# An attention, expert and router kernel: in 21 of the last FFN's 34 steps the router weights come by SBUF transfers instead of a matmul, and the gated product is written to PSUM

## The chip, the cores and the metric

The kernel runs on one core of a Trainium2 chip. The metric is device time in microseconds (us) of one execution. Rows of the trace are printed to 0.01 us. The engines are named as in the profile: PE multiplies matrices, DVE and POOL are vector engines, ACT computes functions and copies, and SP issues transfers.

## The reference, cut to what matters

Two layers of cross attention and FFN on x of shape (2, 512, 128). All that the change touches lies in the last FFN, a shared expert and 32 routed ones, of which each token uses 8:

```python
def _L1_ffn_ref(hidden_states, Wr, br, Wg_s, bg_s, Wu_s, bu_s, Wd_s, bd_s, Wg, bg, Wu, bu, Wd, bd):
    H, I, E, K = (128, 64, 32, 8)
    ...
    aff = jax.nn.sigmoid(jnp.dot(x, Wr) + br)
    top_v, top_i = jax.lax.top_k(aff, K)
    top_w = top_v / (jnp.sum(top_v, axis=-1, keepdims=True) + 1e-09)
    w_full = jnp.zeros((T, E)).at[jnp.arange(T)[:, None], top_i].set(top_w)
    shared = jnp.dot(silu(jnp.dot(x, Wg_s) + bg_s) * (jnp.dot(x, Wu_s) + bu_s), Wd_s) + bd_s
    gate = silu(jnp.einsum('th,ehi->eti', x, Wg) + bg[:, None, :])
    up = jnp.einsum('th,ehi->eti', x, Wu) + bu[:, None, :]
    down = jnp.einsum('eti,eih->eth', gate * up, Wd) + bd[:, None, :]
    routed = jnp.einsum('te,eth->th', w_full, down)
    return shared + routed
```

## The kernel before

The last FFN works with features on the 128 partitions and the 512 tokens of one batch half b along a row. Two experts of 64 hidden features fill the 128 partitions, so 32 experts make 16 pairs; with the shared expert as u = 0 there are 17 units u (`PAIRS`). The list `STEPS` holds 34 steps (u, b), one for each unit and half; unit u + 3 of half 0 stands next to unit u of half 1. Everything below is about one step k.

- PE, `gate_and_up(k)`: three matmuls (high and low parts of weights and input) into bank k % 2 for the gate, three into bank 2 + k % 2 for the up product (L2050, L2051, L2054). It starts when DVE has done `weighted(k - 2)` (`hh_ready`).
- PE, `router_weights(k)`: one matmul (L2065) spreads the two experts' router weights from `w3` over the 128 rows, into bank 5 - k % 2. Its stationary side is a 0/1 matrix that comes with the weights.
- ACT, `silu(k)` (L1349): gate to `sil`.
- DVE, `gated(k)` (L953): up plus bias, times `sil`, to `gu`.
- DVE, `weighted(k)` (L964): `gu` times the router weights in bank 5 - k % 2, to `hh`.
- ACT, `high_hidden(k)` (L1365): the high part of `hh`, to `hhi`.
- DVE, `low_hidden(k)` (L971): `hh` minus `hhi`, to `hlo`; both of its inputs are in SBUF.
- PE, `down(k)`: three matmuls (L2084, L2085, L2087) into bank 6 + b, issued after step k + 2's gate and up. The third waits for `hlo`.

From step 8 on, the order on each engine is the same in every step. PE: gate and up of k, router weights of k, down of k - 2. DVE: gated of k, low of k - 1, weighted of k. ACT: silu of k, high of k - 1. Step 33 is cut into halves, and steps 32 and 33 go down without the high and low parts.

The expert weights come as records: a transfer from HBM to `rec` (three places), then POOL's `split(n)` (L510 cast, L511 copy of the biases, L513 subtraction; the inputs are in SBUF) into one of five places. `split(n)` waits for the down product of unit n - 5, half 1. SP issues record n after `split(n - 3)`. SP's queue is in order: whatever stands behind a wait there waits too.

Of the kernel before, what the change touches and what calls it, by code (L numbers as in the profile page):

```python
# [49 lines left out]
PLAIN = 2  # L50
FOLDED = NSTEP - PLAIN
GW = 3 * P + P
REC = GW + 2
# [53 lines left out]

def build(nc, x_d, ctx2_d, mask_d, watt_d, pack_d, rows_d, gate_d, fc1_d, fc2_d, wout_d, wr_d, rec_d,
          bd_d, out_d):
    with ExitStack() as ctx:  # L110
# [37 lines left out]
        wout = sb("wout", [P, 2, D])  # L148
        wr = sb("wr", [P, E1])
        bd = sb("bd", [3 * E1, D])  # L150

# [26 lines left out]
        wrow = wrow.bitcast(BF16)  # L178
        screp, = lay(arena_c, ([P, T, E0, P // E0],))
        slrep, = lay(arena_c, ([P, T, P // E0, E0],))  # L180
        arena_d = sb("arena_d", [P, E0 * F0])
# [95 lines left out]
        lr_psum aff_ready wsel_ready wT_psum whi_ready w3_ready bd_ready rows_split rec_ready0 rec_ready1 rec_ready2 split_ready  # L277
        bias_ready gate_psum up_psum upw_psum sil_ready gu_ready hh_ready hhi_ready hlo_ready down_done yT_ready
        warm_done outT_psum out_ready stored dve_chain""".split()
# [31 lines left out]
        def spread_count(e):  # L311
            return laid_count(QUADS - 1 - (e + 1) % 2) + 16 * (e // 2 + 1)

        ROW_BANKS = (4, 0)

# [15 lines left out]
        def _(sp):  # L331
# [35 lines left out]
            for e in range(E0):  # L367
# [5 lines left out]
                sp.dma_start(slotb[:, e % LAID, :], own.broadcast_to([P // E0, E0, T * P])).then_inc(Z["laid%d" % (e % 2)], 16)  # L373
            for n in range(3, PAIRS):
                sp.wait_ge(Z["split_ready"], n - 2)
                sp.dma_start(rec[:, n % 3, :], rec_d[n]).then_inc(Z["rec_ready%d" % (n % 3)], 16)
            for n, (t0, t1) in enumerate(((0, TB), (TB, TB + 2), (TB + 2, T))):
# [6 lines left out]
        def _(pool):  # L384
# [78 lines left out]
            for b in range(B):  # L463
# [32 lines left out]
            pool.wait_ge(Z["ylo_ready"], 1)  # L496
            pool.wait_ge(L["few"], 48)
            pool.tensor_copy(bd3[:, :], bd[:, :]).then_inc(Z["bd_ready"], 1)
            pool.wait_ge(Z["bd_ready"], 1)
            pool.tensor_tensor(bd3[2 * E1:3 * E1, :], bd[2 * E1:3 * E1, :], f32(bd3[2 * E1:3 * E1, :]), ALU.subtract)\  # L500
                .then_inc(Z["bd_ready"], 1)
            pool.wait_ge(Z["bd_ready"], 2)


# [26 lines left out]
        def _(dve):  # L531
# [410 lines left out]
            def gated(k):  # L942
# [7 lines left out]
                if u == 0 and k >= 2:  # L950
                    dve.wait_ge(Z["hlo_ready"], k - 1)
                to = gu if u else hh
                dve.scalar_tensor_tensor(to[:, k % 2, :], bank[:, 2 + k % 2, :], bias[:, u % SPLITS, 1:2], sil[:, k % 2, :],  # L953
                                         ALU.add, ALU.mult).then_inc(Z["gu_ready" if u else "hh_ready"], 1)

            def weighted(k):

                if STEPS[k][0]:
                    n = sum(u > 0 for u, _ in STEPS[:k + 1])
                    dve.wait_ge(Z["upw_psum"], n)  # L960
                    dve.wait_ge(Z["gu_ready"], n)
                    if 2 <= k < POOL_LOWS + 2:
# [57 lines left out]
            def last_weighted(h):  # L1020

                k, cs = NSTEP - 1, slice(h * S // 2, (h + 1) * S // 2)
                n = sum(u > 0 for u, _ in STEPS)
                dve.wait_ge(Z["upw_psum"], n)
# [27 lines left out]
        def _(act):  # L1052
# [367 lines left out]
        def _(pe):  # L1420
# [352 lines left out]

            pe.wait_ge(L["few"], 48)
            for b in range(B):
# [178 lines left out]

            pe.wait_ge(L["few"], 48)
            tile = lambda b, i: slice((b * TB + i) * P, (b * TB + i + 1) * P)
# [100 lines left out]
            def router_weights(k):  # L2057

                u, b = STEPS[k]
                if u:  # L2060
                    if u == 1:
                        pe.wait_ge(Z["w3_ready"], 2 * (b + 1))
                    if k == 2:
# [198 lines left out]
```

## Time and profile before

| | |
|---|---|
| median of 3 runs | 235.39 us (235.15 to 235.62) |
| the profiled execution | 235.27 us, its span 233.5 us |
| granted TensorE clock, mean of the span | 1.000 of full speed (2.4 GHz) |
| PE busy | 217.6 us, 93% of the span |
| DVE busy | 167.3 us, 72% |
| ACT busy | 129.3 us, 55% |
| POOL busy | 89.4 us, 38% |

The span runs from the first to the last instruction of the profiled execution; 1.8 us of its time lie outside. Busy shares are means over stages with different limits. Two numbers of a PE row have to be told apart: the length of a matmul (about 0.39 us) is its passage through a pipeline, and the distance between two starts (about 0.23 us) is what one costs when they stand in a row. The same holds, less strongly, for DVE and ACT. The last FFN's steps take the time from about 146 us to the end.

### The profile page before, as it was taken

The numbers are of one execution on the slowest core, as the hardware profiler recorded it, in microseconds if no ns is written. First come the engines' busy times: TensorE is split into PE (matmuls) and PEld (weight loads), VectorE is DVE, ScalarE is ACT, GpSimd is POOL, SyncE is SP. The second block draws the span as 40 slices with busy tenths as digits, with TensorE's granted clock in tenths as the row PEclk, the third lists the DMA queues.
The fourth block names the chain that finished last, engine by engine and source line by source line (L and its number), as shares of the span: only waits on it lengthen the run. The fifth ranks groups of instructions, "written<-read, shape, count | busy, mean of one in ns | idle before, by whom it ended". The sixth has DMA issues, their size and how long they took to land.

```text
span 233.5 us, 3693 instructions
## 1 busy us (share of the span) xinstructions
PE 217.6 (93%) x1205; PEld 154.2 (66%) x1210; DVE 167.3 (72%) x424; ACT 129.3 (55%) x268; POOL 89.4 (38%) x134
## 2 busy tenths in 40 slices
PE   8979999999998778999999998998999999999994
PEld 2446544664456244787788966765888888888884
DVE  2689876670468777754341898888888889888875
ACT  2426657669732536752645675975555555546461
POOL 6225999020649800000592303242543355345000
PEclk9999999999999999999999999999999999999999
DMA  6416758300000000583043000000112211300002
GB/s 212 150 38 158 305 121 348 128 0 0 1 3 0 0 0 4 108 179 75 4 133 93 0 0 4 0 0 0 48 45 61 74 47 47 86 7 0 0 3 90
DMA packets 7448, 15.01 MB, mean 64 GB/s; under 512 B 1283, under 2 KB 2659, under 8 KB 7174
## 3 DMA queue, kind: packets, MB, share of 16 engines
q1 hardware_dynamic: 6598, 14.01, 20.7%
q10 hardware_dynamic: 832, 0.78, 1.1%
q8 instruction: 10, 0.16, 0.3%
q14 instruction: 8, 0.07, 0.1%
HBM read 10.78 MB, written 0.52 MB: 48 GB/s over the span
## 4 chain that ended last, share of the span: by engine, by line
PE 75%; DVE 14%; ACT 5%; issue 3%; POOL 1%; DVEq 0%; ACTq 0%; POOLq 0%
PE bank L2050 6%; PE bank L2054 6%; PE bank L2051 6%; PE bank L1422 5%; PE bank L1562 5%; PE bank L1548 5%; PE bank L1503 4%; PE bank L1906 3%; PE bank L1448 3%; PE bank L1893 3%; PE bank L2087 3%; DVE att L762 3%; PE bank L2065 3%; PE bank L2084 3%; PE bank L2085 3%
## 5 line engine op out<-in xcount | busy, mean ns | idle before, releaser
L1349 ACT ACTIVATE arena_d<-bank,bias 128x512 f32<-128x512 f32 x33 | 22.7, 687 | 29.2 <-PE bank L2054 29.2
L953 DVE SCALAR_TENSOR_TENSOR arena_d<-bank,bias,arena_d 128x512 f32<-128x512 f32 x33 | 24.7, 750 | 9.3 <-ACT arena_d L1349 9.3
L615 DVE TENSOR_REDUCE smax<-bank 128x3 f32<-128x462 f32 (+2 forms) x44 | 25.2, 620 | 8.4 <-PE bank L1503 8.3
L1146 ACT ACTIVATE arena_c<-bank 128x512 f32<-128x512 f32 x40 | 22.6, 598 | 10.2 <-PE bank L1562 5.4
L2050 PE MATMUL bank<-arena_b 128*128 128x512 f32 x68 | 27.0, 397 | 0.4 <-DVE arena_d L964 0.4
L2054 PE MATMUL bank<-arena_b 128*128 128x512 f32 x68 | 26.7, 392 | 0.0
L2051 PE MATMUL bank<-arena_b 128*128 128x512 f32 x68 | 26.6, 391 | 0.0
L510 POOL CAST arena_b<-rec 128x512 fp32r<-128x512 f32 x17 | 13.7, 803 | 28.3 <-PE bank L2087 28.2
L964 DVE TENSOR_TENSOR arena_d<-arena_d,bank 128x512 f32<-128x512 f32 x31 | 21.1, 681 | 0.7 <-PE bank L2065 0.3
L392 POOL TENSOR_TENSOR rstd<-vareps,neghalf 128x4 f32<-128x4 f32 x8 | 8.1, 1012 | 32.6 <-DVE vareps L557 24.8
L1365 ACT CAST arena_a<-arena_d 128x512 fp32r<-128x512 f32 x32 | 19.6, 612 | 1.7 <-DVE arena_d L964 1.6
L971 DVE TENSOR_TENSOR arena_a<-arena_d,arena_a 128x512 fp32r<-128x512 f32 x28 | 20.1, 719 | 0.1
L1503 PE MATMUL bank<-arena_a 96*128 96x462 f32 (+3 forms) x64 | 17.6, 354 | 0.6 <-DVE smax L615 0.4
L1548 PE MATMUL bank<-arena_a 100*128 100x512 f32 x40 | 17.4, 456 | 0.0
L513 POOL TENSOR_TENSOR arena_b<-rec,arena_b 128x384 fp32r<-128x384 f32 x17 | 16.3, 961 | 1.4
L1503 PEld LDWEIGHTS bank<-arena_a 96*128 96x128 f32 x64 | 11.3, 190 | 7.6 <-DVE smax L615 3.1
L2050 PEld LDWEIGHTS bank<-arena_b 128*128 128x128 f32 x68 | 12.8, 188 | 4.1 <-issue 0.8
L1428 PE MATMUL bank<-pack,onesb 128*128 128x512 bf16 x54 | 14.7, 378 | 0.3
L2054 PEld LDWEIGHTS bank<-arena_b 128*128 128x128 f32 x68 | 12.8, 188 | 3.1 <-DVE arena_b L918 0.4
L2051 PEld LDWEIGHTS bank<-arena_b 128*128 128x128 f32 x68 | 12.8, 188 | 2.6
L835 DVE SCALAR_TENSOR_TENSOR arena_e<-bank,wslot,arena_e 128x128 fp32r<-128x128 f32 x8 | 2.8, 351 | 14.5 <-ACT arena_e L1280 14.5
L2065 PE MATMUL bank<-arena_b 96*128 96x512 f32 x32 | 12.8, 399 | 0.3 <-ACT arena_b L1341 0.3
(265 smaller groups left out, 493.7 us busy)
## 6 DMA issues: line engine op xcount, KB each, us to landing
rec<-in_rec SPq DMA_DIRECT2D x17, 257.0 KB, 2.6
arena_d<-in_fc SPq DMA_DIRECT2D x1, 2048.0 KB, 9.2
fc<-in_fc SPq DMA_DIRECT2D x1, 2048.0 KB, 7.9
arena_c<-arena_c SPq DMA_DIRECT2D x8, 256.0 KB, 3.0
arena_a<-yhi SPq DMA_DIRECT2D x14, 64.0 KB, 2.0
x<-in_x SPq DMA_DIRECT2D x2, 256.0 KB, 4.2
arena_a<-ylo SPq DMA_DIRECT2D x7, 64.0 KB, 2.0
pack<-in_pack ACTq DMA_DIRECT2D x1, 382.0 KB, 5.5
```

The source lines that it names most:

```text
L615: dve.tensor_reduce(dst, src, AX.X, ALU.max).then_inc(Z["max_done"], 1)
L953: dve.scalar_tensor_tensor(to[:, k % 2, :], bank[:, 2 + k % 2, :], bias[:, u % SPLITS, 1:2], sil[:, k % 2, :], ALU.add, ALU.mult).then_inc ...
L964: dve.tensor_tensor(hh[:, k % 2, :], gu[:, k % 2, :], bank[:, 5 - k % 2, :], ALU.mult)\
L971: dve.tensor_tensor(hlo[:, k % 2, :], hh[:, k % 2, :], f32(hhi[:, k % 2, :]), ALU.subtract)\
L1146: act.activation(pT[:, n % RING, :], bank[:, 3 + n % 2, :], ACT.Exp, scale=float(DH) ** -0.5)\
L1349: act.activation(sil[:, k % 2, :], bank[:, k % 2, :], f, bias=bias[:, STEPS[k][0] % SPLITS, 0:1])\
L1503: return pe.matmul(to, qs[0:3 * QW, cc % QSLOTS, t * P:(t + 1) * P], ks[0:3 * QW, cc, k0:k1], start=True, stop=True)
L1548: pe.matmul(bank[:, 3 + n % 2, :], ks[0:KQ, cc, j * P:(j + 1) * P], qs[0:KQ, cc % QSLOTS, :], start=True, stop=True).then_inc(Z["score_psu ...
L2050: pe.matmul(d, whi[:, r, w], y3hi[:, cs], start=True, stop=False)
L2051: pe.matmul(d, wlo[:, r, w], y3hi[:, cs], start=False, stop=False)
L2054: ins = pe.matmul(d, whi[:, r, w], y3lo[:, cs], start=False, stop=True)
L2065: pe.matmul(bank[:, 5 - k % 2, :], whi[0:3 * E1, u % SPLITS, 3 * P:GW], w3[:, b * S:(b + 1) * S], start=True, stop=True).then_inc(Z["upw_p ...
```

## The change

- SP issues one more transfer at the start: `rself`, a 0/1 matrix of 96 x 256 in f32, 96 KB, from HBM, behind `bd`. POOL casts it to `rsel` before the first split.
- At steps 8 to 11 PE does one matmul more, `repeat(n)`, and ACT one copy more, `repeated(n)`, from PSUM to `wrep`. After these four, `wrep` holds the router weights of all 16 pairs for both halves, each expert's on eight partitions.
- For steps 12 to 32 (`SPREAD`) SP issues a transfer from SBUF to SBUF, `weights(k)`: 16 partitions of `wrep`, each written to eight partitions of one of six places in `wtok` (`WRING`). It waits for the copy, for the transfer two before it, and from step 18 on for `weighted(k - 6)` (`hh_ready`, k - 5). Records stand between these transfers in the same queue.
- At these 21 steps PE does no `router_weights`. `gated(k)` writes the bank 5 - k % 2 instead of `gu`, and `weighted(k)` multiplies that bank by `wtok`.
- Steps before 12 and step 33 are as before.

```diff
+REPEATS = tuple((8 + 2 * j + b, b, j) for j in range(2) for b in range(B))
+SPREAD = range(12, NSTEP - 1)
+WRING = 6
...
+        wrep, _, wtok = lay(arena_c, ([P, 2 * B, S], [P, 3 * T * E1], [P, WRING, S]))
...
+            sp.dma_start(rself[:, :, :], rsel_d).then_inc(L["few"], 16)
             sp.wait_ge(Z["cleared"], 1)
...
-            for n in range(3, PAIRS):
-                sp.wait_ge(Z["split_ready"], n - 2)
-                sp.dma_start(rec[:, n % 3, :], rec_d[n]).then_inc(Z["rec_ready%d" % (n % 3)], 16)
+
+            def records(n0, n1):
+                for n in range(n0, min(n1, PAIRS)):
+                    sp.wait_ge(Z["split_ready"], n - 2)
+                    sp.dma_start(rec[:, n % 3, :], rec_d[n]).then_inc(Z["rec_ready%d" % (n % 3)], 16)
+
+            def weights(k):
+                u, b = STEPS[k]
+                own = "laid%d" % ((k - SPREAD[0]) % 2)
+                tile, row = divmod(u - 1, E0)
+                sp.wait_ge(Z["sreps_ready"], B + [r[1:] for r in REPEATS].index((b, tile)) + 1)
+                if k - SPREAD[0] >= 2:
+                    sp.wait_ge(Z[own], weights_count(k - 2))
+                if k - SPREAD[0] >= WRING:
+                    sp.wait_ge(Z["hh_ready"], k - WRING + 1)
+                source = wrep[row:P:E0, 2 * tile + b, None, :]
+                sp.dma_start(wtok[:, k % WRING, :], source.broadcast_to([P // E0, E0, S])).then_inc(Z[own], 16)
+
+            last = 3
+            for k in SPREAD:
+                records(last, (k + 4) // 2 + 1)
+                last = (k + 4) // 2 + 1
+                weights(k)
+            records(last, PAIRS)
...
+            pool.tensor_copy(rsel[:, :, :], rself[:, :, :]).then_inc(Z["bd_ready"], 1)
+            pool.wait_ge(Z["bd_ready"], 3)
...
-                to = gu if u else hh
-                dve.scalar_tensor_tensor(to[:, k % 2, :], bank[:, 2 + k % 2, :], bias[:, u % SPLITS, 1:2], sil[:, k % 2, :],
+                to = bank[:, 5 - k % 2, :] if k in SPREAD else (gu if u else hh)[:, k % 2, :]
+                dve.scalar_tensor_tensor(to, bank[:, 2 + k % 2, :], bias[:, u % SPLITS, 1:2], sil[:, k % 2, :],
...
-                    dve.wait_ge(Z["upw_psum"], n)
                     dve.wait_ge(Z["gu_ready"], n)
+                    if k in SPREAD:
+                        dve.wait_ge(Z["laid%d" % ((k - SPREAD[0]) % 2)], weights_count(k))
+                        weights = wtok[:, k % WRING, :]
...
-                    dve.tensor_tensor(hh[:, k % 2, :], gu[:, k % 2, :], bank[:, 5 - k % 2, :], ALU.mult)\
+                    dve.tensor_tensor(hh[:, k % 2, :], weights, bank[:, 5 - k % 2, :], ALU.mult)\
...
+            def repeated(n):
+
+                _, b, tile = REPEATS[n]
+                act.wait_ge(Z["rep_psum"], n + 1)
+                act.copy(wrep[:, 2 * tile + b, :], bank[:, 5 - REPEATS[n][0] % 2, :]).then_inc(Z["sreps_ready"], 1)
+
             for k in range(8, NSTEP - 1):
+                if k in (r[0] for r in REPEATS):
+                    repeated(k - REPEATS[0][0])
...
-                if u:
+                if u and k not in SPREAD:
...
+            def repeat(n):
+
+                k, b, tile = REPEATS[n]
+                pe.wait_ge(Z["bd_ready"], 3)
+                pe.wait_ge(Z["hh_ready"], k - 1)
+                pe.matmul(bank[:, 5 - k % 2, :], rsel[:, tile, :], w3[:, b * S:(b + 1) * S], start=True, stop=True)\
+                    .then_inc(Z["rep_psum"], 1)
```

Two places show how instructions move. First PE, from the gate and up matmuls of a step past 12 to those of the next. Before, where L2065 is the router weights' matmul:

```order
L2050 MATMUL bank<-arena_b 128x512
L2051 MATMUL bank<-arena_b 128x512
L2054 MATMUL bank<-arena_b 128x512
L2065 MATMUL bank<-arena_b 128x512
L2084 MATMUL bank<-arena_a,arena_b 128x512
L2085 MATMUL bank<-arena_a,arena_b 128x512
L2087 MATMUL bank<-arena_a,arena_b 128x512
```

Now, in the changed program (its L2100 to L2104 are gate and up, L2144 to L2147 the down product):

```order
L2100 MATMUL bank<-arena_b 128x512
L2101 MATMUL bank<-arena_b 128x512
L2104 MATMUL bank<-arena_b 128x512
L2144 MATMUL bank<-arena_a,arena_b 128x512
L2145 MATMUL bank<-arena_a,arena_b 128x512
L2147 MATMUL bank<-arena_a,arena_b 128x512
```

A step has nine matmuls in place of ten; the down product follows the up product at once.

Second, SP's queue in the changed program, behind the transfers of the first FFN (L392 is a record, L404 one of `weights(k)`; `arena_c` holds `wrep` and `wtok`):

```order
L392 DMA rec<-in_rec 128x514 [waits split_ready] x6
L404 DMA arena_c<-arena_c 128x1x512 [waits sreps_ready] x2
L392 DMA rec<-in_rec 128x514 [waits split_ready]
L404 DMA arena_c<-arena_c 128x1x512 [waits laid0,sreps_ready]
L404 DMA arena_c<-arena_c 128x1x512 [waits laid1,sreps_ready]
L392 DMA rec<-in_rec 128x514 [waits split_ready]
L404 DMA arena_c<-arena_c 128x1x512 [waits laid0,sreps_ready]
L404 DMA arena_c<-arena_c 128x1x512 [waits laid1,sreps_ready]
L392 DMA rec<-in_rec 128x514 [waits split_ready]
L404 DMA arena_c<-arena_c 128x1x512 [waits hh_ready,laid0,sreps_ready]
```

Before, fourteen records stood there with nothing between them. Now records 3 to 8 come first, then two transfers of weights and one record in turn.

## Rows read from the trace of the kernel before

**Rows 1.** The page, parts 1 and 2: the whole span.

```profile
PE 217.6 (93%) x1205; PEld 154.2 (66%) x1210; DVE 167.3 (72%) x424; ACT 129.3 (55%) x268; POOL 89.4 (38%) x134
...
PEclk9999999999999999999999999999999999999999
```

**Rows 2.** A stage table (length, each engine's busy us, clock, DMA share, GB/s); waits there.

```profile
177.00:225.30 48.30, 48.30 (x213) 39.65 (x212) 41.51 (x64) 25.34 (x42) 18.14 (x27) 1.00 0.13 33
```

```profile
DVE arena_d L953 <- ACT arena_d L1349: 7.1, 20, 0.6
```

**Rows 3.** Timeline of PE (start, length): steps 8, 16, 17 and 32.

```profile
167.90 0.39 PE L2050 MATMUL bank<-arena_b 128*128 128x512 f32 x1
...
186.25 0.39 PE L2050 MATMUL bank<-arena_b 128*128 128x512 f32 x1
...
187.61 0.40 PE L2065 MATMUL bank<-arena_b 96*128 96x512 f32 x1
...
188.31 0.39 PE L2087 MATMUL bank<-arena_a,arena_b 128*128 128x512 f32 x1
188.54 0.39 PE L2050 MATMUL bank<-arena_b 128*128 128x512 f32 x1
...
222.97 0.39 PE L2050 MATMUL bank<-arena_b 128*128 128x512 f32 x1
```

**Rows 4.** Timeline of DVE: one ordinary step, and two after a delay.

```profile
187.91 0.75 DVE L953 SCALAR_TENSOR_TENSOR arena_d<-bank,bias,arena_d 128x512 f32<-128x512 f32 x1 [0.35 <-ACT arena_d L1349]
188.58 0.68 DVE L971 TENSOR_TENSOR arena_a<-arena_d,arena_a 128x512 fp32r<-128x512 f32 x1
189.18 0.68 DVE L964 TENSOR_TENSOR arena_d<-arena_d,bank 128x512 f32<-128x512 f32 x1
...
192.22 0.67 DVE L964 TENSOR_TENSOR arena_d<-arena_d,bank 128x512 f32<-128x512 f32 x1
192.81 0.74 DVE L953 SCALAR_TENSOR_TENSOR arena_d<-bank,bias,arena_d 128x512 f32<-128x512 f32 x1
193.58 0.69 DVE L971 TENSOR_TENSOR arena_a<-arena_d,arena_a 128x512 fp32r<-128x512 f32 x1
194.19 0.68 DVE L964 TENSOR_TENSOR arena_d<-arena_d,bank 128x512 f32<-128x512 f32 x1
194.81 0.75 DVE L953 SCALAR_TENSOR_TENSOR arena_d<-bank,bias,arena_d 128x512 f32<-128x512 f32 x1
```

**Rows 5.** ACT: silu and cast in the timeline; a copy out of PSUM by form.

```profile
187.19 0.69 ACT L1349 ACTIVATE arena_d<-bank,bias 128x512 f32<-128x512 f32 x1 [1.10 <-PE bank L2054]
...
192.92 0.62 ACT L1365 CAST arena_a<-arena_d 128x512 fp32r<-128x512 f32 x1 [0.46 <-DVE arena_d L964]
```

```profile
L1070 ACT COPY xnT<-bank 128x512 f32<-128x512 f32 x2 | 1.2, 586 | 0.6 <-PE bank L1422 0.6
```

**Rows 6.** Timeline of POOL and DVE where a split meets `low_hidden`.

```profile
186.55 0.89 POOL L510 CAST arena_b<-rec 128x512 fp32r<-128x512 f32 x1 [2.46 <-PE bank L2087]
...
191.14 0.61 POOL L510 CAST arena_b<-rec 128x512 fp32r<-128x512 f32 x1 [2.62 <-PE bank L2087]
191.16 1.13 DVE L971 TENSOR_TENSOR arena_a<-arena_d,arena_a 128x512 fp32r<-128x512 f32 x1
```

**Rows 7.** Transfers: landing of L373 and of L376 (records); the stage of L373.

```profile
L373 SPq DMA_DIRECT2D arena_c<-arena_c x8: 528/528/607, 94.4 to 106.5; - x8
...
DMA to landing us min/median/max: 2.9/3.0/3.6
```

```profile
DMA to landing us min/median/max: 2.5/2.6/2.8
```

```profile
94.00:107.00 13.00, 12.90 (x89) 10.26 (x88) 8.95 (x17) 7.90 (x23) 0.00 (x0) 1.00 0.65 141
```

**Rows 8.** Timelines of POOL and SP where the new cast and load fall.

```profile
129.85 1.01 POOL L392 TENSOR_TENSOR rstd<-vareps,neghalf 128x4 f32<-128x4 f32 x1 [5.98 <-DVE vareps L867]
```

```profile
5.50 0.89 SPq L343 DMA_DIRECT2D rows<-in_rows  x3
14.24 0.61 SPq L353 DMA_DIRECT2D arena_a<-yhi  x1
```

More of the change, by code:

```diff
@@ L105, with build @@
 FIRST = PACK["vmask"][0]
-def build(nc, x_d, ctx2_d, mask_d, watt_d, pack_d, rows_d, gate_d, fc1_d, fc2_d, wout_d, wr_d, rec_d,
+def build(nc, x_d, ctx2_d, mask_d, watt_d, pack_d, rows_d, gate_d, fc1_d, fc2_d, wout_d, wr_d, rsel_d, rec_d,
           bd_d, out_d):
@@ L149, in build @@
         wr = sb("wr", [P, E1])
+        rself = sb("rself", [3 * E1, 2, P])
+        rsel = sb("rsel", [3 * E1, 2, P], F32R)
         bd = sb("bd", [3 * E1, D])
@@ L277, in build @@
         lr_psum aff_ready wsel_ready wT_psum whi_ready w3_ready bd_ready rows_split rec_ready0 rec_ready1 rec_ready2 split_ready
-        bias_ready gate_psum up_psum upw_psum sil_ready gu_ready hh_ready hhi_ready hlo_ready down_done yT_ready
+        bias_ready rep_psum gate_psum up_psum upw_psum sil_ready gu_ready hh_ready hhi_ready hlo_ready down_done yT_ready
         warm_done outT_psum out_ready stored dve_chain""".split()
@@ L312, in spread_count, with weights_count, turned_count @@
             return laid_count(QUADS - 1 - (e + 1) % 2) + 16 * (e // 2 + 1)
+        def weights_count(k):
+            j = k - SPREAD[0]
+            return spread_count(E0 - 2 + j % 2) + 16 * (j // 2 + 1)
+        def turned_count(k):
+            return sum(u > 0 and j not in SPREAD for j, (u, _) in enumerate(STEPS[:k + 1]))
         ROW_BANKS = (4, 0)
@@ L496, in _ @@
             pool.wait_ge(Z["ylo_ready"], 1)
-            pool.wait_ge(L["few"], 48)
+            pool.wait_ge(L["few"], 64)
             pool.tensor_copy(bd3[:, :], bd[:, :]).then_inc(Z["bd_ready"], 1)
@@ L959, in weighted @@
                     n = sum(u > 0 for u, _ in STEPS[:k + 1])
-                    dve.wait_ge(Z["upw_psum"], n)
                     dve.wait_ge(Z["gu_ready"], n)
+                    if k in SPREAD:
+                        dve.wait_ge(Z["laid%d" % ((k - SPREAD[0]) % 2)], weights_count(k))
+                        weights = wtok[:, k % WRING, :]
+                    else:
+                        dve.wait_ge(Z["upw_psum"], turned_count(k))
+                        weights = gu[:, k % 2, :]
                     if 2 <= k < POOL_LOWS + 2:
                         dve.wait_ge(Z["hlo_ready"], k - 1)
-                    dve.tensor_tensor(hh[:, k % 2, :], gu[:, k % 2, :], bank[:, 5 - k % 2, :], ALU.mult)\
+                    dve.tensor_tensor(hh[:, k % 2, :], weights, bank[:, 5 - k % 2, :], ALU.mult)\
                         .then_inc(Z["hh_ready"], 1)
@@ L1023, in last_weighted @@
                 n = sum(u > 0 for u, _ in STEPS)
-                dve.wait_ge(Z["upw_psum"], n)
+                dve.wait_ge(Z["upw_psum"], turned_count(k))
                 dve.wait_ge(Z["gu_ready"], n + h)
@@ L1772, in _ @@
             score_rows(1)
-            pe.wait_ge(L["few"], 48)
+            pe.wait_ge(L["few"], 64)
             for b in range(B):
@@ L1953, in _ @@
             pe.wait_ge(Z["centred_ready"], 1)
-            pe.wait_ge(L["few"], 48)
+            pe.wait_ge(L["few"], 64)
             tile = lambda b, i: slice((b * TB + i) * P, (b * TB + i + 1) * P)
@@ L2059, in router_weights @@
                 u, b = STEPS[k]
-                if u:
+                if u and k not in SPREAD:
                     if u == 1:
                         pe.wait_ge(Z["w3_ready"], 2 * (b + 1))
+                    if k in (r[0] for r in REPEATS):
+                        pe.wait_ge(Z["sreps_ready"], B + k - REPEATS[0][0] + 1)
                     if k == 2:
@@ L2159, in _ @@
                     router_weights(k)
+                if k in (r[0] for r in REPEATS):
+                    repeat(k - REPEATS[0][0])
                 gate_and_up(k)
@@ L2223 @@
     parts = {**consts, **vectors}
+    rsel = np.zeros((3 * E1, 2, P), np.float32)
+    for part in range(2):
+        rsel[part * E1 + 16 * (row[:, None] * 0 + np.arange(2)[None, :]) + 2 * (row % E0)[:, None] + (row // 64)[:, None],
+             np.arange(2)[None, :], row[:, None]] = 1
     rec = np.zeros((PAIRS, P, REC), np.float32)
@@ L2250 @@
         "wr": i["L1_ffn_Wr"],
+        "rsel": rsel,
         "rec": rec,
```

## The prediction

> **What bounds the kernel now.** I read the page's busy shares first. PE is busy for 93% of the span, at full granted clock in all 40 slices [rows 1]. A mean over stages doesn't tell what one stage is worth, so the stage table for steps 12 to 32 came next: PE fills all of its 48.30 us, DVE 41.51, ACT 25.34, POOL 18.14 [rows 2]. Then the waits of that stage: DVE waits for silu 20 times, 7.1 us in all, 0.34 us in an ordinary step [rows 2, 4]. So DVE, the next busiest engine, follows PE's pace.
>
> The timeline gives that pace. Step 8 starts at 167.90 and step 32 at 222.97: 24 steps of 2.295 us [rows 3]. A step has ten matmuls, each 0.229 us from start to start. From a step's start at 186.25, silu starts 0.94 later, gated 1.66, low 2.33, weighted 2.93, and weighted ends at 3.61 (189.86) [rows 3 to 5]. PE needs it two steps on, at 4.59, so there are 0.98 us of margin. PE waits for nobody here, and a matmul taken from every step is a matmul of time, until another engine's loop becomes longer than nine matmuls: 2.065 us.
>
> **The change part by part.**
>
> Removed: 21 matmuls of steps 12 to 32 on PE: 21 x 0.229 = 4.82 us.
>
> Added on PE: the repeats of steps 8 to 11, the same size: 4 x 0.229 = 0.92 us. Net -17 matmuls, -3.90 us.
>
> Added on ACT: four copies out of PSUM at 0.59 us [rows 5]. The repeat goes first in its step, so its copy can start about 0.5 after the step's start, as silu starts 0.49 after the start of its third matmul (0.94 less two starts), and end at 1.1; silu comes at 0.94 + 0.23 = 1.17. PE's router weights in the same bank stand 1.6 after the step's start and find the copy done. Cost nothing; if the copy ended late it would shift one silu, inside a margin of 0.98.
>
> Added on SP and POOL early: the load of 96 KB is issued where SP then sits idle until 14.24, the rows it pushes back by some 0.6 us are used much later [rows 8]. The cast on POOL (96 x 256) is below the 0.61 of a 128 x 512 cast [rows 6], and POOL sits idle for 5.98 us after the five splits, before the rstd that others wait for [rows 8]. Cost nothing; without that cover it would be 0.6.
>
> DVE: same count, other places. Can it keep 2.065? After a delay it runs without waiting for PE. There weighted to weighted is 194.19 - 192.22 = 1.97 us, gated to gated 2.00 [rows 4]. Even this holds a wait: low (193.58) follows gated by 0.77 because ACT's cast ends at 193.54 [rows 5]. DVE alone needs 0.67 + 0.60 + 0.59 = 1.86 (187.91 to 188.58 to 189.18, and 192.22 to 192.81) [rows 4]. So DVE's loop is 1.86 and the loop through the cast 1.98; both fit into 2.065, the longer with 0.08 to spare.
>
> The unknown is gated's write to PSUM; DVE writes no bank in the trace of before. Below, it could gain a little, which would be worth nothing with PE in front. Reading a bank costs DVE nothing against SBUF: weighted 0.68 with a bank, low 0.68 without [rows 4]. Gated itself, three operands and one bank, takes 0.75. I take the distance between those forms, +0.07, as the price of another PSUM operand: DVE's loop 1.93, still hidden. At the other end stands a second pass over the 512 elements, +0.60, as long as one more instruction [rows 4]. It is free up to 2.065 - 1.86 = 0.20. Weighted's new input `wtok` takes the place of `gu`, SBUF for SBUF: nothing.
>
> SP's transfers: `weights(k)` has the shape in bytes of L373 in the first FFN (16 source partitions, 2 KB rows, 256 KB), which landed in 2.9 to 3.6 us [rows 7]. There the 16 engines had a share of 0.65 at 141 GB/s, 217 GB/s if full: 1.2 us for 256 KB. Records move 33 GB/s at a share of 0.13: 254 GB/s, 1.0 us each [rows 2, 7]. Two steps carry two transfers of weights and one record, 3.5 us of 4.13. Two of weights in flight give one per 1.5 to 1.8 us, 2.0 to 2.3 with the record between. The first is issued when the copy of step 8 is done, near 169.0. The last, 20 later, is wanted at 178.0 + 20 x 2.065 + 2.93 = 222.2 (step 12 starts four steps of 2.52 after 167.90). That holds while (222.2 - 169.0 - 3.0) / 20 = 2.5 us suffice for each. Six places mean that one is issued five steps, 10 us, ahead. What stands behind a wait in SP's queue is records: record n waits for split(n - 3) and is used three splits, 12 us, later, and lands in 2.6. All hidden.
>
> What gets tight is the margin. It falls from 0.98 to 4.13 - 3.61 = 0.52. And POOL comes nearer. Its cast started 0.53 after the down product's third matmul (186.55, against 188.31 less a step) [rows 3, 6], 0.26 after low. That matmul now starts 8 x 0.229 = 1.84 into the step, the cast at 2.36, low at 2.33. In the one case where the cast came first, by 0.02, low took 1.13 instead of 0.68 [rows 6]. The Trainium skill, SBUF — State Buffer, section Who interferes with whom, states that a DVE instruction with two SBUF inputs and a GpSimd instruction that reads SBUF lock each other out, whichever starts first; the trace agrees (1.13 against 0.68).
>
> If the cast wins each time, low loses up to 0.45 every second step. But two loops of 1.98 leave 0.17 of 4.13, so DVE falls behind, low arrives later in the cast and waits less; the two balance where low waits 0.17, 0.3 us late, and weighted ends at about 3.61 + 0.3 + 0.2 = 4.1, just in time. Only delays on top reach PE. In the trace of before, low at 191.16 was already 0.29 late (2.62 after 188.54) and lost 0.45 more: 0.74 against a margin of 0.52 is 0.2. One or two such cases: 0.3 us.
>
> Sum, from the profiled execution's 235.27: -4.82 + 0.92 + 0.3 = 231.7. The median of the runs shown, 235.39, is 0.12 above the profiled execution: 231.8.
>
> **The rivals.**
>
> PE keeps the pace, 231.8, 231.1 to 232.4: 62%. Both loops fit, with numbers from a stretch in which DVE really ran alone. Against: 0.08 us of room is little.
>
> DVE and POOL set the pace: 20%. If low loses 0.45 in every second step and the lag does not shorten it (say because PE is held and POOL's start moves with it), two steps take 2 x 1.98 + 0.45 = 4.41 instead of 4.59: 10.5 x 0.18 = 1.9 us won, 0.9 of it given back to the repeats, 234.4. Around it lies everything from 232.4 to 234.9. The Trainium skill, SBUF — State Buffer, section Who interferes with whom, says that the one that comes first keeps the shared port for its whole instruction: with POOL first every time, that would give these 234.4.
>
> The write to PSUM is slow, and the kernel slower: 6%. It decides from a loop of 2.295 + 0.92 / 21 = 2.34 on, that is an extra 0.48 on gated. At the far bound, 0.60, the loop is 2.46: 21 x 0.165 + 0.92 = 4.4 us more, 239.8. For it: no row shows such a write. Against: banks are read at full pace.
>
> The weights land late: 4%. From 2.5 us a transfer on, DVE waits for `wtok`; from 2.7 on, 20 x 0.2 us eat the gain, and the kernel is slower. At 3.0 it would be 241. The stage of L373 had nothing else to move, so the mix with records is not shown; but the bound of 2.3 is well inside.
>
> The change is made and nothing is gained, 235.4 within what can be told apart: 5%, as a part of the two before (an extra of 0.43 to 0.48, or 2.7 us a transfer), or PE slower by something else in the same stage. More gained than 4.3 us: 3%.
>
> **How the numbers follow.** The time is that of the first case. The range leaves out the upper end of the second case, no change and slower, and the last 3%: 231.1 to 234.4. The likeliest case alone is 231.1 to 232.4. About 0.2%, 0.5 us, can be told from no change here. Faster: 62 + 20 + 3 = 85%. Same: 5%. Slower: 6 + 4 = 10%.
>
> **What would show each step.** Starts of PE's first gate matmul 2.06 to 2.08 us apart from step 12 on, and 2.52 in steps 8 to 11. PE without idle in the stage, DVE's idle before gated down from 0.34 to about 0.1. Gated 0.75 to 0.82 long. Low near 0.68, with 0.8 to 1.1 in some steps where POOL's cast starts within 0.5 of it. No wait of weighted for a transfer, transfers of weights landing in 3 to 4.5 us. Rows of the copies at steps 8 to 11 ending before silu. Wrong would be the forecast if gated were over 0.95 long, if weighted waited for transfers, or if every second low were over 1 us with PE waiting for weighted.

## The result, and the profile after

| | before | changed |
|---|---|---|
| median of 4 runs each | 235.50 us (235.15 to 235.95) | 232.57 us (232.18 to 232.80) |
| the profiled execution | 235.27 us, span 233.5 us | 232.80 us, span 231.0 us |
| granted TensorE clock, mean of the span | 1.000 | 1.000 |

The ratio is 0.9881, with an interval from 0.9867 to 0.9894: the changed kernel is 2.9 us faster, where 3.6 were forecast. It is inside the range of 231.1 to 234.4, but past the end of the likeliest case (232.4) and just inside the case in which DVE and POOL set the pace.

The page of the changed kernel, parts 1 and 2, answers to [rows 1]:

```profile
PE 213.9 (93%) x1188; PEld 149.5 (65%) x1193; DVE 168.7 (73%) x424; ACT 133.8 (58%) x272; POOL 91.1 (39%) x135
...
PEclk9999999999999999999999999999999999999999
```

PE has 17 matmuls less, as the change says, and the clock is full as before. The page alone doesn't show what was missed. The stage table does (columns as in [rows 2]); its first row is steps 12 to 32, its second the 14 steps 16 to 29 within them:

```profile
177.97:222.33 44.36, 44.36 (x190) 34.62 (x189) 43.43 (x64) 27.16 (x42) 19.42 (x27) 1.00 0.54 140
186.14:216.20 30.06, 30.06 (x127) 22.83 (x127) 29.80 (x43) 18.36 (x29) 15.08 (x21) 1.00 0.62 158
```

The 21 steps took 44.36 us, against 48.19 before (step 12 at 177.08, step 33 at 225.27). PE still reads as busy throughout, but so does DVE now: 29.80 of 30.06 in the second row. A matmul that waits is longer in these rows, so PE's busy time doesn't tell who sets the pace; the starts of a step's first matmul do. They are 2.04 us apart in steps 12 to 15 and 30 to 32. In steps 16 to 29 they are 2.11 and 2.17 to 2.19 apart in turn, 2.147 on average (30.06 / 14). The waits between 178 and 222 us name the cause (engine, line and what it waited for; us, times, longest):

```profile
POOL arena_b L547 <- PE bank L2147: 19.1, 9, 3.1
...
PEld bank L2100 <- DVE arena_d L1006: 2.2, 7, 0.3
```

Before, DVE waited 20 times for silu, 7.1 us [rows 2]. Now PE's weight load waits seven times for weighted (L1006), once in every second step from 16 to 29, and DVE's wait for silu has come down to 0.3 us (the end of the second row below). DVE's groups, steps 12 to 32 and their edges (count, busy us, mean ns, idle before):

```profile
L1013 DVE TENSOR_TENSOR arena_a<-arena_d,arena_a 128x512 fp32r<-128x512 f32 x23 | 18.4, 801 | 0.3
L990 DVE SCALAR_TENSOR_TENSOR bank<-bank,bias,arena_d 128x512 f32<-128x512 f32 x21 | 15.8, 752 | 0.6 <-ACT arena_d L1391 0.3
L1006 DVE TENSOR_TENSOR arena_d<-arena_c,bank 128x512 f32<-128x512 f32 x20 | 13.6, 679 | 0.0
```

Gated (L990), now writing a bank, takes 0.752 us on average, and was 0.75 before [rows 4]. Weighted (L1006) is at 0.68. Low (L1013) has a mean of 0.80, where all lows but one took 0.68 to 0.71 before, and this mean hides two kinds of step. The timeline of one pair of them, all engines, with PE's other matmuls and DVE's gated and weighted left out:

```profile
207.60 0.40 PE L2100 MATMUL bank<-arena_b 128*128 128x512 f32 x1
207.90 0.61 POOL L547 CAST arena_b<-rec 128x512 fp32r<-128x512 f32 x1 [2.00 <-PE bank L2147]
208.03 1.03 DVE L1013 TENSOR_TENSOR arena_a<-arena_d,arena_a 128x512 fp32r<-128x512 f32 x1
...
209.18 1.01 POOL L550 TENSOR_TENSOR arena_b<-rec,arena_b 128x384 fp32r<-128x384 f32 x1
...
209.71 0.19 PEld L2100 LDWEIGHTS bank<-arena_b 128*128 128x128 f32 x1 [0.32 <-DVE arena_d L1006]
209.71 0.50 PE L2100 MATMUL bank<-arena_b 128*128 128x512 f32 x1
210.34 0.69 DVE L1013 TENSOR_TENSOR arena_a<-arena_d,arena_a 128x512 fp32r<-128x512 f32 x1
...
211.90 0.40 PE L2100 MATMUL bank<-arena_b 128*128 128x512 f32 x1
212.20 0.61 POOL L547 CAST arena_b<-rec 128x512 fp32r<-128x512 f32 x1 [2.00 <-PE bank L2147]
```

POOL's cast starts 0.13 us before low, which then takes 1.03; in the next step no instruction of POOL is running when low starts (the subtraction has ended at 210.19), and low takes 0.69. The pair is 211.90 - 207.60 = 4.30 us, where PE alone needs 4.08. The next cast comes 4.30 after the last, and so the meeting repeats.

**The account.** Steps 8 to 11 took 10.19 us against 9.18, +1.01. Steps 12 to 32 took 44.36 against 48.19, -3.83. Step 8 starts at 167.78 against 167.90, -0.12 (a difference with no meaning: over the profiles of this study step 8 starts anywhere from 167.64 to 168.27). From step 33 on nothing changed. The sum is -2.94, and DVE's last instruction starts 2.94 earlier (227.45 against 230.39), which is also what the medians say. The two spans differ by 2.5 only, because in this execution SP issued the last output transfer 0.87 us behind the one before it, against 0.38 in the kernel before and at most 0.39 in every other profile of this study; here the first of them also took 3.1 us to land, against 2.0. Why is open.

### The profile page after: what moved, and what is told of

Its sections match the earlier page's. It is cut to its first block, busy times and chain, and to the rows that moved or that the text cites. A ratio compares the mean times of both kernels' runs of the same rounds, so it can differ in the third digit from the quotient of the medians.

```text
span 231.0 us, 3709 instructions
## 1 busy us (share of the span) xinstructions
PE 213.9 (93%) x1188; PEld 149.5 (65%) x1193; DVE 168.7 (73%) x424; ACT 133.8 (58%) x272; POOL 91.1 (39%) x135
## 4 chain that ended last, share of the span: by engine, by line
PE 72%; DVE 16%; ACT 5%; issue 3%; DMA 1%; POOL 1%; DVEq 0%; ACTq 0%; POOLq 0%
PE bank L2100 7%; PE bank L2104 6%; PE bank L2101 6%; PE bank L1472 6%; PE bank L1612 5%; PE bank L1598 5%; PE bank L1553 4%; PE bank L1956 3%; PE bank L1943 3%; PE bank L2147 3%; DVE att L799 3%; PE bank L2144 3%; PE bank L2145 3%; PE bank L1966 2%; DVE smax L652 2%
## 5 line engine op out<-in xcount | busy, mean ns | idle before, releaser
L2100 PE MATMUL bank<-arena_b 128*128 128x512 f32 x68 | 27.9, 410 | 0.4 <-DVE arena_d L1006 0.4
L2104 PE MATMUL bank<-arena_b 128*128 128x512 f32 x68 | 26.7, 393 | 0.0
L2101 PE MATMUL bank<-arena_b 128*128 128x512 f32 x68 | 26.6, 391 | 0.0
L547 POOL CAST arena_b<-rec 128x512 fp32r<-128x512 f32 x17 | 12.7, 747 | 25.4 <-PE bank L2147 25.3
L1013 DVE TENSOR_TENSOR arena_a<-arena_d,arena_a 128x512 fp32r<-128x512 f32 x28 | 22.4, 799 | 0.3
L2100 PEld LDWEIGHTS bank<-arena_b 128*128 128x128 f32 x68 | 12.8, 188 | 6.6 <-DVE arena_d L1006 2.5
L990 DVE SCALAR_TENSOR_TENSOR bank<-bank,bias,arena_d 128x512 f32<-128x512 f32 x21 | 15.8, 752 | 0.6 <-ACT arena_d L1391 0.3
L2104 PEld LDWEIGHTS bank<-arena_b 128*128 128x128 f32 x68 | 12.8, 188 | 3.3 <-DVE arena_b L955 0.4
L1006 DVE TENSOR_TENSOR arena_d<-arena_c,bank 128x512 f32<-128x512 f32 x21 | 14.3, 679 | 0.0
```

The costliest lines, as they stand in the source:

```text
L990: dve.scalar_tensor_tensor(to, bank[:, 2 + k % 2, :], bias[:, u % SPLITS, 1:2], sil[:, k % 2, :], ALU.add, ALU.mult).then_inc(Z["gu_ready" ...
L1013: dve.tensor_tensor(hlo[:, k % 2, :], hh[:, k % 2, :], f32(hhi[:, k % 2, :]), ALU.subtract)\
L2100: pe.matmul(d, whi[:, r, w], y3hi[:, cs], start=True, stop=False)
L2101: pe.matmul(d, wlo[:, r, w], y3hi[:, cs], start=False, stop=False)
L2104: ins = pe.matmul(d, whi[:, r, w], y3lo[:, cs], start=False, stop=True)
```

## The experiments

Three theories of what had cost the steps their 2.04 us. The first: POOL's cast locks low in every second step, and since both hang on PE's pace, the lock lasts. The second: the transfers into `wtok` slow the engines. The third: gated's write to a bank takes or blocks something. Each kernel is the changed kernel with one edit unless said otherwise; the ratios are against the kernel before. By ratio, the changed kernel is at 0.9881; 0.001 is 0.24 us.

### The split placed around low

From unit 8 on, POOL's cast waits until the low of the same step is through, and the subtraction is cut in two, the second part behind the next low. Nothing is left out.

```diff
+                if n >= 8:
+                    pool.wait_ge(Z["hlo_ready"], STEPS.index((n - SPLITS, 1)) + 2)
...
-                pool.tensor_tensor(wlo[:, r, :], rec[:, n % 3, 0:3 * P], f32(whi[:, r, 0:3 * P]), ALU.subtract)\
+                first = P if n >= 8 else 0
+                if first:
+                    pool.tensor_tensor(wlo[:, r, 0:first], rec[:, n % 3, 0:first], f32(whi[:, r, 0:first]), ALU.subtract)
+                    pool.wait_ge(Z["hlo_ready"], STEPS.index((n - SPLITS, 1)) + 3)
+                pool.tensor_tensor(wlo[:, r, first:], rec[:, n % 3, first:3 * P], f32(whi[:, r, first:3 * P]), ALU.subtract)\
```

> Edit: from unit 8 on, POOL's cast of a split waits until low of the same PE step is done, and its subtraction is cut in two, the second part waiting for the next low, so that no POOL instruction stands where DVE's low comes. Theory 1 (low and POOL's split lock each other out: low 1.02 instead of 0.69 us in every second step, the pair of steps 4.30 instead of 4.09): lows 0.68 long, steps 2.04 us apart through the whole stretch, 14 steps x 0.107 = 1.5 us less than the changed kernel's 232.6: 231.1, a ratio of 0.981 to the kernel before. Theory 2 (the transfers into SBUF slow the engines) and theory 3 (the write to PSUM makes DVE's loop longer): unchanged at 232.6, a ratio of 0.988, steps still 2.15.

Measured: 231.36 us (230.93 to 231.47), ratio 0.9829 [0.9813, 0.9845]. DVE's low in this kernel, and then its stage table for steps 12 to 32:

```profile
L1019 DVE TENSOR_TENSOR arena_a<-arena_d,arena_a 128x512 fp32r<-128x512 f32 x23 | 15.7, 683 | 0.0
```

```profile
178.35:221.49 43.14, 43.14 (x190) 35.39 (x189) 40.69 (x64) 26.54 (x42) 17.02 (x36) 1.00 0.56 141
```

No low is longer than 0.70 any more, and the 21 steps take 43.14 us, 1.22 less than in the changed kernel. DVE's busy time has fallen by 2.7 us, more than the time: the rest of it lay beside PE. How POOL's three pieces now fall around low, in the timeline:

```profile
195.99 0.61 POOL L549 CAST arena_b<-rec 128x512 fp32r<-128x512 f32 x1 [1.34 <-DVE arena_a L1019]
...
196.81 0.46 POOL L554 TENSOR_TENSOR arena_b<-rec,arena_b 128x128 fp32r<-128x128 f32 x1
197.19 0.68 DVE L1019 TENSOR_TENSOR arena_a<-arena_d,arena_a 128x512 fp32r<-128x512 f32 x1
...
197.95 0.74 POOL L556 TENSOR_TENSOR arena_b<-rec,arena_b 128x256 fp32r<-128x256 f32 x1 [0.68 <-DVE arena_a L1019]
```

The first part of the subtraction has only 0.08 us left when low starts, and low isn't longer for it. Five steps still take 2.07 to 2.14, and 0.24 of the 1.46 us found below is left. In the longest of them PE's weight load waits 0.22 for the split (at 190.64); what makes the other four longer was not looked into.

### The split made small

From unit 8 on, cast and subtraction convert 4 columns instead of 512 and 384. The weights of these units are therefore wrong; all else runs as before.

```diff
-                pool.tensor_copy(whi[:, r, :], rec[:, n % 3, 0:GW]).then_inc(Z["bias_ready"], 1)
+                pool.tensor_copy(whi[:, r, 0:GW if n < 8 else 4], rec[:, n % 3, 0:GW if n < 8 else 4]).then_inc(Z["bias_ready"], 1)
...
-                pool.tensor_tensor(wlo[:, r, :], rec[:, n % 3, 0:3 * P], f32(whi[:, r, 0:3 * P]), ALU.subtract)\
+                c = 3 * P if n < 8 else 4
+                pool.tensor_tensor(wlo[:, r, 0:c], rec[:, n % 3, 0:c], f32(whi[:, r, 0:c]), ALU.subtract)\
```

> Edit: the splits of units 8 to 16 convert only 4 columns of each record, at the old places in POOL's queue, so the weights of these units are wrong and POOL's work in the stretch is nearly gone. Theory 1: the lock is gone with it; lows 0.68, steps 2.04, 231.1 us. Theories 2 and 3: 232.6 us.

Measured: 230.82 us (three runs from 230.73 to 230.83, one at 232.21), ratio 0.9823 [0.9793, 0.9854]. Lows take 0.68 to 0.70, and the 21 steps take 42.90 us, 20 of them 2.04 and one 2.10:

```profile
177.83:220.73 42.90, 42.90 (x191) 35.42 (x189) 40.71 (x64) 26.74 (x42) 8.91 (x27) 1.00 0.56 143
```

With POOL's long instructions gone PE has its full pace, though gated writes the bank and all transfers run. The price of all meetings of POOL's split with DVE is 44.36 - 42.90 = 1.46 us; the experiment before, which moves the meetings with low alone, gives 1.22 of it back.

### Six transfers instead of 21

Only the first six `weights(k)` are issued; later steps multiply by what lies in the six places, so they use the router weights of other pairs. DVE's wait for the transfers is limited to these six in the same edit.

```diff
-                weights(k)
+                if k - SPREAD[0] < WRING:
+                    weights(k)
```

> Edit: only the first six transfers of router weights (steps 12 to 17) are made; later steps read the places as they are, so their router weights are those of earlier pairs. 15 of 21 transfers of 256 KB are gone. Theory 1: the lock stays, steps 2.15, 232.6 us, within 0.3. Theory 2: steps 2.04 to 2.07 from step 18 on, 231.1 to 231.5 us.

Measured: 233.64 us (232.39 to 234.29, 5 runs), ratio 0.9918 [0.9887, 0.9948]. The DMA share from 187 to 216 us is 0.13 in place of 0.61, and nothing of the lock has gone. The stage table for that stretch, and low by form:

```profile
187.00:216.00 29.00, 29.00 (x123) 22.03 (x122) 28.77 (x42) 17.73 (x27) 14.58 (x21) 1.00 0.13 38
```

```profile
L1015 DVE TENSOR_TENSOR arena_a<-arena_d,arena_a 128x512 fp32r<-128x512 f32 x23 | 18.4, 799 | 0.3
```

The steps alternate 2.11 and 2.18 as in the changed kernel. The second theory falls. The profiled execution took 232.39; that the median is 1.1 us above the changed kernel's has no explanation in this profile, and stays open.

### Gated to SBUF, the weights still by transfer

```diff
-                to = bank[:, 5 - k % 2, :] if k in SPREAD else (gu if u else hh)[:, k % 2, :]
+                to = (gu if u else hh)[:, k % 2, :]
...
-                    dve.tensor_tensor(hh[:, k % 2, :], weights, bank[:, 5 - k % 2, :], ALU.mult)\
+                    other = gu[:, k % 2, :] if k in SPREAD else bank[:, 5 - k % 2, :]
+                    dve.tensor_tensor(hh[:, k % 2, :], weights, other, ALU.mult)\
```

> Edit: the gated product goes to SBUF as before the change, so weighted reads two SBUF operands; all else as in the changed kernel. Theory 1: weighted is now a second instruction per step that POOL's split and DVE lock each other out on; lows and weighteds of 0.9 to 1.1 us, a pair of steps 4.4 to 4.8 us, 233.5 to 236.5 us. Theory 3 (the write to PSUM costs): faster than the changed kernel, 231.5 us or less. Theory 2: 232.6.

Measured: 232.55 us (232.44 to 232.62), ratio 0.9883 [0.9866, 0.9899]: the same as the changed kernel. The third theory falls here, and by the second experiment, where PE has its full pace with gated in a bank. My expectation by the first was 233.5 to 236.5 us, with weighted locked by POOL in many steps now that both of its inputs are in SBUF; it missed. Weighted by form, then weighted and POOL in two stretches of the timeline:

```profile
L1007 DVE TENSOR_TENSOR arena_d<-arena_c,arena_d 128x512 f32<-128x512 f32 x20 | 14.0, 702 | 0.0
```

```profile
182.28 1.14 POOL L547 CAST arena_b<-rec 128x512 fp32r<-128x512 f32 x1 [1.95 <-PE bank L2148]
182.87 1.10 DVE L1007 TENSOR_TENSOR arena_d<-arena_c,arena_d 128x512 f32<-128x512 f32 x1
...
184.09 1.02 POOL L550 TENSOR_TENSOR arena_b<-rec,arena_b 128x384 fp32r<-128x384 f32 x1
...
196.27 0.68 DVE L1007 TENSOR_TENSOR arena_d<-arena_c,arena_d 128x512 f32<-128x512 f32 x1
196.47 1.36 POOL L550 TENSOR_TENSOR arena_b<-rec,arena_b 128x384 fp32r<-128x384 f32 x1
```

The mean of 0.702 hides one weighted of 1.10 among 19 of about 0.68. The one of 1.10 started while the cast still had 0.55 us to run; a low of 1.00 followed (184.66), and step 15 took 2.39. In the changed kernel weighted reads a bank at this place, and took 0.68 beside the same cast (182.94, shown further down). In the later steps weighted starts 0.20 before the subtraction, so it is POOL that waits, up to 0.35 us, and POOL has time to spare in this kernel. The 21 steps take 44.64 us against 44.36.

### Only the cast behind low

The first experiment's wait ahead of the cast, with the subtraction left whole.

```diff
+                if n >= 8:
+                    pool.wait_ge(Z["hlo_ready"], STEPS.index((n - SPLITS, 1)) + 2)
```

> Edit: only POOL's cast waits for low (from unit 8 on), its subtraction follows it uncut. Theory 1 in numbers: the cast starts about 3.05 into PE's step, the subtraction at 3.85 and ends at 4.75, the next low comes at 4.35 and waits about 0.3; a pair of steps is 4.2 instead of 4.30, about 0.7 us less than the changed kernel: 231.9 (231.5 to 232.3). Were the cast alone the harm, it would be as fast as with the cut subtraction, ratio 0.983, 231.3.

Measured: 234.00 us (233.71 to 234.43), ratio 0.9946 [0.9932, 0.9961], 1.4 us slower than the changed kernel where 231.9 was expected. The timeline:

```profile
196.78 0.62 POOL L549 CAST arena_b<-rec 128x512 fp32r<-128x512 f32 x1 [2.68 <-DVE arena_a L1015]
...
197.60 1.01 POOL L552 TENSOR_TENSOR arena_b<-rec,arena_b 128x384 fp32r<-128x384 f32 x1
197.90 1.25 DVE L1015 TENSOR_TENSOR arena_a<-arena_d,arena_a 128x512 fp32r<-128x512 f32 x1
```

The low that was spared is followed by one that meets the subtraction, 0.30 us after its start and with 0.71 of it left. It takes 1.25, where the one before, free of it, took 0.69. A pair of steps takes 4.37 to 4.53, 4.46 on average over steps 16 to 29. I had expected low to come later in the subtraction and wait about 0.3. It can't drift: the split now hangs on low itself, and from step 19 on the subtraction starts 0.30 before every second low.

This gives the lock's size a third point. Low's extra over 0.68 against what POOL's instruction still had to run when low started: 0.45 for 0.59 (191.14 + 0.61 - 191.16, [rows 6]), 0.34 (1.03 less the 0.69 of the next low) for 0.48 (207.90 + 0.61 - 208.03), 0.57 for 0.71. Each time it is the rest less 0.14. The same holds where POOL comes second: its cast of 0.61 takes 1.14, 0.53 more, when low has 0.67 left (182.34 + 0.68 - 182.35, in the changed kernel). The Trainium skill, SBUF — State Buffer, section SBUF: two separate sides, says that the one that starts first has the shared pair of ports for its whole instruction and the other fully blocks; the trace agrees but for these 0.14 us.

### Low first, and gated to SBUF

The edits of the first and the fourth experiment together.

> Edit: POOL's split placed behind the lows and cut, as in the first experiment, and the gated product to SBUF, so that weighted too reads two SBUF operands. If the PSUM target matters only through the lock, it matters here, where POOL's cast then meets weighted, ends 0.6 later and runs into the next low: 231.8 to 232.6 against 231.4. If the target is worth nothing at all: the first experiment's ratio, 0.983.

Measured: 233.69 us (233.61 to 234.33), ratio 0.9938 [0.9923, 0.9953]. Lows average 0.684, and yet the kernel is 2.3 us slower than with gated in PSUM, and 1.1 above the upper end of what was expected. Its waits between 178 and 222 us, then two of POOL's groups:

```profile
PEld bank L2107 <- POOL arena_b L556: 4.0, 9, 0.6
```

```profile
L556 POOL TENSOR_TENSOR arena_b<-rec,arena_b 128x256 fp32r<-128x256 f32 x9 | 9.8, 1092 | 6.7 <-DVE arena_a L1020 6.7
L549 POOL CAST arena_b<-rec 128x512 fp32r<-128x512 f32 x9 | 7.9, 881 | 11.8 <-DVE arena_a L1020 11.8
```

POOL's cast takes 0.88 instead of 0.61 and the second part of the subtraction 1.09 instead of 0.71, and PE waits nine times for the split. In the timeline POOL's second part starts 0.15 to 0.17 us after a weighted, and its cast from step 14 on 0.24 to 0.25 after one, and weighted is now an instruction of two SBUF inputs; that this is the lock again is read from these starts and lengths and wasn't tested further. So writing gated to a bank is worth nothing as long as POOL has slack (the fourth experiment), and 2.3 us (by the medians) as soon as the split is late enough for PE to want it.

### Two places for the weights instead of six

```diff
-WRING = 6
+WRING = 2
```

> Edit: two places in place of six for the laid weights, so a transfer starts when weighted of two steps before is done. Weighted starts 3.4 us after that, and transfers land in 2.8 to 4.8 us. Hidden transfers (the prediction's term) need the look-ahead: with two places I expect weighted to wait 0 to 1.4 us where a record lies between, and 233 to 238 us. Unchanged at 232.6 would say that six places were not needed.

Measured: 233.25 us (232.76 to 233.81), ratio 0.9914 [0.9893, 0.9934], 0.7 above the changed kernel. The waits between 178 and 222 us:

```profile
POOL arena_b L547 <- DMA rec<-in_rec: 17.7, 7, 3.1
...
DVE arena_d L1006 <- DMA arena_c<-arena_c: 0.8, 1, 0.8
```

Weighted waits once for a transfer. Beyond that the records are late: in SP's queue they stand behind transfers that now wait for weighted, and POOL, which waited for PE nine times in the changed kernel, waits seven times for a record. Three steps take 2.47 to 2.57 us. The late split also meets low with its subtraction: six lows take 0.89 to 1.34. How much of the 0.7 is the one and how much the other wasn't separated. Six places keep both away, as the prediction counted.

### Low first, and two steps more by transfer

The first experiment's split, and `SPREAD` from step 10 on instead of 12. The copies of steps 8 and 9 are ready by then. Nothing is left out.

```diff
-SPREAD = range(12, NSTEP - 1)
+SPREAD = range(10, NSTEP - 1)
```

> Edit: the first experiment's split, and laid weights from step 10 instead of 12: two matmuls of PE less. A 96-row matmul has been worth 0.254 us in the traces (2.295 against 2.042 a step; 2.549 with one more), so 0.51 us less than the first experiment: ratio 0.981, 230.8 us. If the transfers of steps 10 and 11 came late (they can start when steps 8 and 9 have been copied), 231.3 or more.

Measured: 230.75 us (230.50 to 231.02), ratio 0.9807 [0.9792, 0.9822], the fastest kernel of this study with the whole computation: 4.5 us under the kernel before, where the change alone brings 2.8 to 2.9. Steps 10 and 11 take 2.29 and 2.30 instead of 2.55.

### The control: the split of the first experiment in the kernel before

> Control. Edit: the same placing and cutting of POOL's split, in the kernel before the change. There PE waits for nobody and low is 0.68 long but once, so theory 1 expects no change, ratio 0.998 to 1.002. If the split's placing were worth something by itself, the ratio would be below 0.998.

Measured: 235.23 us over 10 runs, ratio 1.000 [0.9991, 1.001]. In the kernel before the meetings cost no time: low comes first in all of them but one, so it is POOL's cast that is longer (0.89, [rows 6]), and neither that nor the one low of 1.13 moves the end. The same edit gave 1.2 us in the changed kernel and nothing here.

### One step by transfer instead of 21

The repeats and their copies stay, `SPREAD` holds step 32 alone: the cost of the preparation by itself.

```diff
-SPREAD = range(12, NSTEP - 1)
+SPREAD = range(NSTEP - 2, NSTEP - 1)
```

> Edit: the changed kernel with laid weights at step 32 alone; the four repeats and copies, the load and the cast remain. It shows what the change costs before it wins anything: 4 - 1 matmuls of 0.254 are 0.76 us more than before, ratio 1.0032; by the prediction's 0.229 it would be 0.69, 1.0029; copies or load that are not hidden would add to it.

Measured: 235.82 us over 8 runs, ratio 1.0025 [1.0015, 1.0035], 0.6 us slower than before. Steps 8 to 11 take 2.55 each and step 32 takes 2.04: four steps longer by 0.254, one shorter by 0.25, +0.76. From the start of step 8 to that of step 33 it is 58.09 against 57.37, +0.72, since the kernel before has two steps there that are longer by 0.03 together. The interval holds 0.254 as well as 0.229 for a matmul; it is the steps' starts that tell them apart.

## Why the prediction was right, and where a step of it failed

Right was the direction and where the gain comes from: PE set the pace, and a matmul less in each step is a step shorter by that matmul. The forecast of 3.6 us less came out as 2.9, by two terms that pull in opposite directions: -0.4 and +1.2 us. That the time still lies in the range is owed in part to this, and to the range's taking in part of the second case. By the signs that the prediction set itself, its first case is wrong: every second low from step 16 to 29 is over 1 us, with PE waiting for weighted.

**"The two balance", 0.3 us: this step failed.** The stalls cost 44.36 - 21 x 2.042 = 1.5 us (experiments one and two: 1.2 and 1.5 come back). The prediction had low lose 0.45 in every second step, DVE fall behind, and low then arrive later in the cast and wait less, down to 0.17. DVE did fall behind, within four steps, but by a way that the prediction doesn't have. Low and cast in steps 14 and 15 of the changed kernel:

```profile
182.34 0.68 DVE L1013 TENSOR_TENSOR arena_a<-arena_d,arena_a 128x512 fp32r<-128x512 f32 x1
182.35 1.14 POOL L547 CAST arena_b<-rec 128x512 fp32r<-128x512 f32 x1 [1.95 <-PE bank L2147]
182.94 0.68 DVE L1006 TENSOR_TENSOR arena_d<-arena_c,bank 128x512 f32<-128x512 f32 x1
...
183.71 1.02 POOL L550 TENSOR_TENSOR arena_b<-rec,arena_b 128x384 fp32r<-128x384 f32 x1
184.38 0.90 DVE L1013 TENSOR_TENSOR arena_a<-arena_d,arena_a 128x512 fp32r<-128x512 f32 x1
```

At this meeting low came first, and POOL's cast paid: 1.14 in place of 0.61. That made the subtraction late, and the next low, starting with 0.35 us of it to go, took 0.90. The next cast (186.44) was then 0.12 ahead of its low, and so was every one after it. The prediction counted what low loses to the cast, and not what a delayed POOL gives back to the next low.

As soon as weighted is late for PE, PE waits, its down product comes later by the same amount, and so does POOL's cast, which hangs on it. The distance between cast and low stays at 0.12 to 0.14, low goes on losing 0.34, and a pair takes 2 x 1.98 + 0.34 = 4.30 instead of 4.08. Seven pairs at 0.22 are the 1.5 us. This is the rival in which DVE and POOL set the pace, by the very reason given there in brackets ("because PE is held and POOL's start moves with it"), and milder than priced: 0.34 instead of 0.45, and for 14 of the 21 steps, from the first fixed meeting until the splits end. I weighed this case at 20%. The rule of the Trainium skill that stood beside it (SBUF — State Buffer, section SBUF: two separate sides) spoke for the right case; the time named with it, 234.4, is 1.8 us above the measured one.

**A matmul at 0.229: mis-sized.** A step without the router weights takes 2.042 and not 2.065, one with a repeat 2.547 and not 2.52. Removed or added, this matmul is worth 0.25. The starts show where it goes: after a matmul of 96 rows, the next ones of 128 rows start 0.23 to 0.24 apart, and in a row of 128 rows 0.227. The timeline of the changed kernel's step 8, with the repeat (L2125), and of a late step without one (three matmuls left out):

```profile
167.78 0.40 PE L2125 MATMUL bank<-arena_b,rsel 96*128 96x512 f32 x1
168.02 0.40 PE L2100 MATMUL bank<-arena_b 128*128 128x512 f32 x1
168.25 0.40 PE L2101 MATMUL bank<-arena_b 128*128 128x512 f32 x1
168.49 0.39 PE L2104 MATMUL bank<-arena_b 128*128 128x512 f32 x1
168.72 0.39 PE L2100 MATMUL bank<-arena_b 128*128 128x512 f32 x1
```

```profile
217.57 0.39 PE L2144 MATMUL bank<-arena_a,arena_b 128*128 128x512 f32 x1
...
218.48 0.39 PE L2101 MATMUL bank<-arena_b 128*128 128x512 f32 x1
```

Four distances make 0.94 us in the first, 0.91 in the second: 0.03 more, which with the matmul's own 0.227 is the 0.25. Why is open. The smaller stationary side fits both places and wasn't tested by itself, and another reason is possible: at the start of step 16 (186.14) of the changed kernel, where PE had stopped for 0.01 us and no matmul of 96 rows stands near, three distances also make 0.70 instead of 0.68. An average over ten matmuls was not the price of one. The term for the 21 is -5.31 instead of -4.82, that for the repeats +1.02 instead of +0.92.

The sum with the measured terms is -5.31 + 1.02 + 1.48 - 0.12 = -2.93, and -2.9 was measured. The terms are read from the same starts as the total, so this shows that none is missing, and no more.

**The unknown write to PSUM: right.** Gated takes 0.752 with a bank as target, 0.750 before and 0.744 in the fourth experiment, so that even the +0.07 taken as its price isn't there; the far bound of +0.60 is excluded.

**The copies: right.** All four copies are through before silu starts; at step 11 at 176.45:

```profile
175.86 0.59 ACT L1455 COPY arena_c<-bank 128x512 f32<-128x512 f32 x1 [0.59 <-PE bank L2125]
176.62 0.69 ACT L1391 ACTIVATE arena_d<-bank,bias 128x512 f32<-128x512 f32 x1 [0.17 <-PE bank L2104]
```

**The transfers: right.** The weights' transfers landed in 2.8 to 4.8 us (median 3.1), the records in 2.5 to 3.8 (median 3.0), both a little slower than alone [rows 7], and a little wider than the 3 to 4.5 that was forecast for the weights:

```profile
L404 SPq DMA_DIRECT2D arena_c<-arena_c x21: 528/529/535, 168.8 to 211.7; - x21
...
DMA to landing us min/median/max: 2.8/3.1/4.8
```

The last is issued at 211.7, against step 32's weighted 11.5 us later (223.22). No instruction of DVE waits for them in the changed kernel, and taking 15 of them away gained nothing.

**The load and the cast early: right.** Step 8 starts no later than before (167.78 against 167.90).

## What to carry to other kernels

When two engines' instructions can lock each other out, ask first what each one's start hangs on. If both hang on the same pace, directly or by way of the engine that waits for them, their distance can become fixed, and a meeting once in two steps is then paid every time instead of drifting apart. The cure here was to place the slack engine's work by a wait on the other's result, cut into pieces that fit the gap. Look where each piece ends, since a wait that only moved the meeting to a longer instruction made it worse (4.46 a pair instead of 4.30). Before an instruction is removed from the engine that sets the pace, take the next engine's longest loop with all its collisions in it, on both sides: a slack engine that pays for one meeting comes late to the next. The room of 0.06 us a step (2.04 against 1.98) did not absorb a single low of 0.90.

## What the runs showed of the hardware that was not expected

- The locked-out instruction pays the remaining time of the other less 0.14 us: low 0.45 for 0.59, 0.34 for 0.48, 0.57 for 0.71, and POOL's cast 0.53 for 0.67.
- Weighted with two SBUF inputs took 0.68 in 19 of 20 steps and cost POOL up to 0.35, where it came first, and took 1.10 in the one where POOL's cast did; with an input in a bank it took 0.68 beside the same cast. In the medians the same edit was worth nothing at one placing of POOL's work and 2.3 us at another.
- A matmul with a 96-row stationary side among 128-row ones costs 0.25 us, not its own 0.23; the cause is open.
